# A factorization-machine tower on one Trainium2 core: layer 1 of the first half tile moved behind its layer 0, the first tile loaded in two batches, layer 0 in six products and a rest

### Which function is being tuned?

```python
e = jnp.stack([tbl_f[ids[:, f]] for f in range(39)], axis=1)   # (2048, 39, 16), float32

def _cin_layer(h, h0, W, b):
    z = jnp.einsum('bhd,bmd->bhmd', h, h0)
    z = z.reshape(z.shape[0], -1, z.shape[-1])
    return jax.nn.relu(jnp.einsum('oc,bcd->bod', W, z) + b[None, :, None])

y0 = _cin_layer(e, e, W0, b0)                         # layer 0: 39 x 39 pairs -> 128
next_hidden, direct0 = y0[:, :64, :], y0[:, 64:, :]
direct1 = _cin_layer(next_hidden, e, W1, b1)          # layer 1: 64 x 39 pairs -> 128
z = jnp.sum(jnp.concatenate([direct0, direct1], axis=1), axis=-1)
h = jnp.maximum(jnp.concatenate([z, dense_ctx], axis=1) @ W_top1 + b_top1, 0.0)
h = jnp.maximum(h @ W_top2 + b_top2, 0.0)
y = h @ W_top3
```

### What does the change do?

Layer 0 is laid out anew. Of its seven products per bank six stay, with seven spare rows (124 rows) in two of them. The first, of 117 rows, becomes a rest of 64 rows per bank; both banks of it lie over each other on 128 partitions, so that VectorE forms it in one 128x512 instruction, and TensorE takes it with two matmuls, one on partitions 0 to 63 and one on 64 to 127, into different banks. The rest has tiles of its own (`left_tiles`).

In the first tile, the gathered fields are transposed, staged, written and read back in two batches (32 fields, then 7), and layer 1 of half 0 follows on layer 0 of half 0, ahead of layer 0 of half 1. The x tiles of half 1 of that tile go into buffers that are not yet in use (`spare_head`, `spare_right`, `spare_lefts`). ScalarE issues the first writes of the hidden rows itself. Layer 0 has a PSUM accumulator for each half, where the transposes had twice as much room. Ten matmuls on constants stand ahead of TensorE's first layer 0, and fourteen behind it; they go into layer 1's accumulator, which layer 1 starts anew.

```diff
 GROUPS = 3
...
-SHIFT_BASE_STEP = [(9, 1), (24, 1), (18, 2), (24, 3), (4, 3)]
+SHIFT_BASE_STEP = [(0, 1), (3, 1), (6, 1), (0, 0), (17, 0)]
...
-X_ORDER = (0, 2, 1, 3, 4)
-XROWS = max(b + s * (GROUPS - 1) for b, s in SHIFT_BASE_STEP) + F
+X_ORDER = (3, 0, 1, 2, 4)
...
+LEFT = (NX, NX)
+LEFT_SHIFTS = (18, 19)
+LEFT_ROWS = 32
+HALF = P // NBANK
...
+SPARE = F - LEFT_ROWS
+SPARE_FROM = {0: LEFT_ROWS, 3: (LEFT_ROWS + LEFT_SHIFTS[0]) % F, 4: (LEFT_ROWS + LEFT_SHIFTS[1]) % F}
+SPARE_PAIRS = ((0, 3), (0, 4))
+ROWS0 = P0 + SPARE
+LANDED = {j: 16 * (1 + (j in SPARE_FROM)) for j in range(NX)}
+LEFT_LANDED = 16 * 2 * NBANK
...
+BATCHES = ((0, PIECES - 1), (PIECES - 1, PIECES))
+FIELDS_IN = [(lo * P // D, min(hi * P // D, F)) for lo, hi in BATCHES]
+EARLY_ROWS = {j: FIELDS_IN[0][1] - base - step * (GROUPS - 1) for j, (base, step) in enumerate(SHIFT_BASE_STEP)}
+EARLY_SPARES = [j for j, f in SPARE_FROM.items() if f + SPARE <= FIELDS_IN[0][1]]
...
-UNITS0 = [[(0, 2)], [(0, 3), (1, 3), (2, 3)], [(0, 4), (1, 4), (2, 4)]]
+UNITS0 = [[LEFT], [(0, 3), (1, 3), (2, 3)], [(0, 4), (1, 4), (2, 4)]]
...
 L1_ODD = plus(C0, C0, C1, C0)
+FIRST_L1, FIRST_L0_ODD = C0, plus(C0, C1)
...
+        x_rows0 = head_tiles[0:ROWS0]
+        left_tiles = sb("left_tiles", [P, 2, BANK])
...
+        spare_head, spare_right = t_tiles[:, 1], feat_a[:, 0:COLS]
+        spare_lefts = feat_a[:, COLS:2 * COLS].rearrange("p (a c) -> p a c", c=BANK)
...
-        ps_0 = ps("ps_0", [P, COLS])
+        ps_x = ps("ps_x", [P, COLS])
+        ps_0 = [ps(f"ps_0{h}", [P, COLS]) for h in range(HALVES)]
...
+        def left_view(i, h, side, q):
+            rows = x_dram[i]
+            shift, apart = ((0, 0), (LEFT_SHIFTS[0], LEFT_SHIFTS[1] - LEFT_SHIFTS[0]))[side]
+            return bass.AP(rows.tensor, rows.offset + shift * (D * P) + h * COLS + q * BANK,
+                           [[D * P, LEFT_ROWS], [apart * D * P, len(LEFT_SHIFTS)], [1, BANK]])
...
+                sp.wait_ge(first_staged, 1)
+                sp.dma_start(to(0, PIECES - 1), x_stage[:, 0:PIECES - 1, :]).then_inc(first_written[0], 16)
+                sp.dma_start(to(XD, AGAIN), x_stage[:, 0:AGAIN, :]).then_inc(first_written[0], 16)
+            def load_first_x():
+                def left(side):
+                    for q in range(NBANK):
+                        sp.dma_start(left_tiles[q * HALF:(q + 1) * HALF, side, :], left_view(0, 0, side, q))\
+                            .then_inc(first_left, 16)
+                def spares(j):
+                    sp.dma_start(head_tiles[P0:ROWS0, j, :], spare_view(0, 0, j)).then_inc(first_x[j], 16)
+                def part(j, begin, end):
+                    sp.dma_start(x_tiles[begin * GROUPS:end * GROUPS, j, :], x_part_view(j, begin, end))\
+                        .then_inc(first_x[j], 16)
+                sp.wait_ge(first_written[0], 32)
+                left(0)
+                for j in X_ORDER:
+                    part(j, 0, EARLY_ROWS[j])
+                for j in EARLY_SPARES:
+                    spares(j)
+                sp.wait_ge(first_written[1], 16)
+                left(1)
+                for j in X_ORDER:
+                    part(j, EARLY_ROWS[j], F)
+                    if j in SPARE_FROM and j not in EARLY_SPARES:
+                        spares(j)
...
+            def load_second_x():
+                for q in range(NBANK):
+                    for side in range(2):
+                        sp.dma_start(spare_lefts[q * HALF:(q + 1) * HALF, side, :], left_view(0, 1, side, q))\
+                            .then_inc(second_left, 16)
+                for j in X_ORDER:
+                    tile = spare_right if j == NX - 1 else spare_head[:, j, :]
...
+                sp.wait_ge(units_formed, last_use)
                 sp.wait_ge(x_written, written)
+                for side, q, view in lefts:
+                    sp.dma_start(left_tiles[q * HALF:(q + 1) * HALF, side, :], view).then_inc(left_loaded, 16)
                 for j in X_ORDER:
                     sp.dma_start(x_tiles[:, j, :], views[j]).then_inc(x_loaded[j], 16)
-            def load_s(i, h, done=None, turn=None):
+                    if j in SPARE_FROM:
+                        sp.dma_start(head_tiles[P0:ROWS0, j, :], spares[j]).then_inc(x_loaded[j], 16)
...
-            write_x(0)
-            load_x(0, 0)
-            load_s(0, 0)
-            load_x(0, 1, C0.units)
-            write_y(0, 0)
+            write_first_x()
+            load_first_x()
+            load_first_s(S_FREE[0][0])
             load_t(0, 0)
-            write_y(0, 1)
+            load_first_s(S_FREE[1][0])
+            load_second_x()
+            load_second_s(*S_FREE[0])
+            write_x(1)
+            load_x(1, 0, FIRST_L1.units)
+            load_second_s(*S_FREE[1])
             load_t(0, 1)
...
+            load_x(1, 1, L1_ODD.units)
+            write_y(1, 0)
+            load_t(1, 0)
+            load_s(1, 0, 0, L1_ODD)
...
+            def transpose_first(n, rows):
+                lo, hi = BATCHES[n]
+                begin, end = FIELDS_IN[n]
+                pe.wait_ge(first_gathered[n], 16 * (end - begin))
+                for t in range(lo, hi):
+                    lines = P if t < PIECES - 1 else LAST_PIECE
+                    last = nc.tensor.transpose(ps_x[0:lines, t * P:(t + 1) * P], rows[:, t * P:t * P + lines],
+                                               ident_sb[:])
+                last.then_inc(first_transposed if n == 0 else x_transposed, 1)
+            def keep_busy(count):
+                for _ in range(count):
+                    nc.tensor.matmul(ps_1[:, 0:BANK], ident_sb[:], w1_sb[:, 0:BANK // OUT, :],
+                                     start=True, stop=True)
+            def left_part(acc, slot, first):
+                weights = w0_sb[:, PLAIN0.index(LEFT), :]
+                for q in range(NBANK):
+                    rows = slice(q * HALF, (q + 1) * HALF)
+                    mm = nc.tensor.matmul(acc[:, q * BANK:(q + 1) * BANK], weights[rows], unit_ring[rows, slot, 0, :],
+                                          start=first, stop=False)
+                mm.then_inc(plains_used, 1)
...
+                if unit == [LEFT]:
+                    assert not last
+                    left_part(acc, slot, first)
+                    return
...
-            transpose_x(emb[0])
+            for n in range(len(BATCHES)):
+                transpose_first(n, emb[0])
             pe.wait_ge(weights_summed, 1)
             pe.wait_ge(weights_split, 1)
-            layer0(0, PROLOGUE)
-            def layer0_odd(i):
+            keep_busy(10)
+            layer0(0, PROLOGUE, 0)
+            keep_busy(14)
...
+            def layer0_odd(i, turn=L0_ODD):
+                if not (isinstance(i, int) and i == 0):
+                    pe.wait_ge(l0_evacuated, i * HALVES)
+                layer0(i, turn, 1)
...
+                pe.wait_ge(l1_evacuated, i * HALVES + 1)
+                layer1(i, turn, hook=hook, hook_at=hook_at)
...
+            def layer0_even(i):
                 pe.wait_ge(l0_evacuated, i * HALVES + 1)
...
+                layer0(i, L0_EVEN, 0)
...
-            layer1_even(0, hook=lambda: next_x(1, 1, 16 * F))
+            layer1_even(0, FIRST_L1, hook=lambda: next_x(1, 1, 16 * F), hook_at=2)
+            layer0_odd(0, FIRST_L0_ODD)
             layer0_even(0)
             layer1_odd(0)
...
+                act.wait_ge(x_staged, 1)
+                act.dma_start(x_dram[0, whole:XD], x_stage[0:LAST_PIECE, PIECES - 1, :]).then_inc(first_written[1], 16)
+            def write_y(i, h):
+                act.wait_ge(hidden_ready, 2 * i + h + 1)
+                act.dma_start(y_dram[i, h], hidden[:]).then_inc(y_written[h], 16)
...
-                nc.scalar.activation(hidden[:], ps_0[0:H1, :], ACT.Relu, bias=b0_sb[0:H1]).then_inc(hidden_ready, 1)
+                nc.scalar.activation(hidden[:], ps_0[h][0:H1, :], ACT.Relu, bias=b0_sb[0:H1]).then_inc(hidden_ready, 1)
+                if write:
+                    write_y(tile, h)
...
-            evacuate0(0, PROLOGUE, 0, 0)
+            stage_first()
+            evacuate0(0, PROLOGUE, 0, 0, write=True)
...
+            highs1(0, FIRST_L1, slice(None))
+            act.wait_ge(first_written[0], 32)
+            act.wait_ge(first_written[1], 16)
+            stage_x(1)
+            evacuate1(0, FIRST_L1, 0)
+            evacuate0(0, FIRST_L0_ODD, 0, 1, write=True)
+            highs1(0, L1_ODD, slice(0, AHEAD))
...
+            def form_left(slot, lefts):
+                nc.vector.tensor_tensor(unit_ring[:, slot, 0, :], lefts[:, 0, :], lefts[:, 1, :],
+                                        ALU.mult).then_inc(units_formed, 1)
...
-                        form(slot, granule, left, right)
+                        if unit == [LEFT]:
+                            form_left((turn.units + formed) % NUNIT, spare_lefts if left is spare else left_tiles)
+                        else:
```

(154 more changed lines are left out.)

76 lines of the change are left out of this document (45 added, 31 removed).

### What does the profiler show before the change?

The page is one execution under the profiler, slowest core; times in us unless marked ns, Lnnn a source line. Parts: engine busy times, 40 slices in busy tenths (PEclk is TensorE's granted clock), DMA queues, the critical chain, the costliest instruction groups (busy, mean ns, idle before and its releaser), DMA issues.

```text
span 1534.9 us, 14836 instructions
## 1 busy us (share of the span) xinstructions
PE 1445.9 (94%) x4384; PEld 818.7 (53%) x4384; DVE 1409.7 (92%) x1006; ACT 546.1 (36%) x452; POOL 1035.8 (67%) x643
## 2 busy tenths in 40 slices
PE   0189999999999999999999999999999999999999
PEld 0035555555555555555555555555555555555557
DVE  1068999999999999999999999999999999999972
ACT  0022434334333343334233343333233333343346
POOL 7788888888888886798888888885988860000000
PEclk9989999999999999999999999999999999999999
DMA  2478877777777877667768877676667776564500
GB/s 68 107 182 208 196 184 183 184 176 181 184 169 185 195 184 180 176 172 178 183 171 193 191 185 185 157 185 189 173 171 197 183 182 187 161 178 117 151 0 1
DMA packets 105999, 254.53 MB, mean 166 GB/s; under 512 B 19169, under 2 KB 47697, under 8 KB 105962
## 3 DMA queue, kind: packets, MB, share of 16 engines
q1 hardware_dynamic: 85530, 248.83, 62.6%
q0 software_dynamic: 20448, 5.45, 4.5%
HBM read 236.50 MB, written 17.70 MB: 166 GB/s over the span
## 4 chain that ended last, share of the span: by engine, by line
DVE 44%; PE 26%; issue 20%; DMA 5%; POOL 2%; DVEq 1%; SPq 1%; ACT 0%; POOLq 0%; ACTq 0%
DVE unit_ring L778 31%; PE ps L449 16%; DVE low_ring L817 11%; PE ps L459 7%; DMA s_tiles<-x_rows 3%; POOL emb L418 2%; DVE feat_a L862 2%; DMA x_tiles<-x_rows 2%; DVE direct_sums L855 1%; DMA y_rows<-hidden 1%; PE ps L557 0%; PE ps L559 0%; PE ps L558 0%; DVEq L796 0%; PE ps_x L559 0%
## 5 line engine op out<-in xcount | busy, mean ns | idle before, releaser
L418 POOL DMA_INDIRECT emb<-in_tbl,ids_ring x624 | 1026.6, 1645 | 190.1 <-issue 190.1
L449 PE MATMUL ps<-unit_ring,w_sb 128*128 128x512 f32 (+1 forms) x2176 | 986.4, 597 | 27.4 <-DVE unit_ring L778 25.2
L778 DVE TENSOR_TENSOR unit_ring<-s_tiles,t_tiles 128x1024 f32<-128x1024 f32 (+1 forms) x512 | 740.2, 1489 | 0.9 <-DMA s_tiles<-x_rows 0.2
L449 PEld LDWEIGHTS ps<-unit_ring,w_sb 128*128 128x128 f32 (+1 forms) x2176 | 411.7, 191 | 457.6 <-issue 413.2
L637 ACT ACTIVATE high_ring<-unit_ring 128x1536 fp32r<-128x1536 f32 (+1 forms) x256 | 323.8, 1271 | 554.0 <-DVE unit_ring L778 549.3
L817 DVE TENSOR_TENSOR low_ring<-unit_ring,high_ring 128x1536 fp32r<-128x1536 f32 (+1 forms) x256 | 381.4, 1490 | 6.3 <-ACT high_ring L637 6.3
L459 PE MATMUL ps<-high_ring,w_high 128*128 128x512 f32 x640 | 353.7, 553 | 3.6 <-DVE low_ring L817 3.6
L778 DVE TENSOR_TENSOR unit_ring<-x_tiles 117x1536 f32<-117x1536 f32 (+1 forms) x160 | 253.0, 1650 | 70.3 <-DMA x_tiles<-x_rows 70.3
L459 PE MATMUL ps<-low_ring,w_high 128*128 128x512 f32 x640 | 251.9, 394 | 0.0
L459 PE MATMUL ps<-high_ring,w_low 128*128 128x512 f32 x640 | 249.2, 389 | 0.0
L459 PEld LDWEIGHTS ps<-high_ring,w_high 128*128 128x128 f32 x640 | 120.6, 188 | 82.1 <-issue 57.2
(11 more groups left out here) (39 smaller groups left out, 196.8 us busy)
## 6 DMA issues: line engine op xcount, KB each, us to landing
s_tiles<-x_rows SPq DMA_DIRECT2D x160, 512.0 KB, 9.8
x_tiles<-x_rows SPq DMA_DIRECT2D x160, 468.0 KB
t_tiles<-y_rows SPq DMA_DIRECT2D x128, 512.0 KB, 8.1
emb<-in_tbl,ids_ring POOLq DMA_INDIRECT x624
x_rows<-x_stage SPq DMA_DIRECT2D x32, 256.0 KB, 2.4
y_rows<-hidden SPq DMA_DIRECT2D x32, 256.0 KB, 6.7
x_tiles<-in_wt SPq DMA_DIRECT2D x2, 512.0 KB, 7.5
x_rows<-x_stage SPq DMA_DIRECT2D x16, 56.0 KB, 2.0
```

The lines of the kernel that those rows point to most:

```text
L418: nc.gpsimd.indirect_dma_start(out=emb[i % EMBS][:, f * D:(f + 1) * D], out_offset=None, in_=tables[f], in_offset=bass.IndirectOffsetOnAxi ...
L449: mm = nc.tensor.matmul(acc[:, q * BANK:(q + 1) * BANK], weights[:, order.index(pair), :], unit_ring[0:rows, slot, n * len(banks) + at, :] ...
L778: nc.vector.tensor_tensor(out[:, 0:len(unit) * len(banks), :], operand(left, [a for a, _ in unit]), operand(right, [b for _, b in unit]), ...
```

### How fast was the old version?

| | before |
|---|---|
| time, median of 3 runs | 1537.43 us (1536.2 to 1538.57) |
| profiled execution, its own time | 1536.87 us |
| its span in the trace | 1534.9 us |
| PE busy | 1445.9 us (94%) |
| DVE (VectorE) busy | 1409.7 us (92%) |
| ACT busy | 546.1 us (36%) |
| POOL busy | 1035.8 us (67%) |
| memory traffic over the span | 166 GB/s |

### Did it help?

Change in run time: +0.39%.

The change made the kernel slower: 1542.65 us (1539.88 to 1545.67) against 1537.72 us (1536.2 to 1538.57), six runs each, a ratio of 1.0039 with a 95% interval of 1.0029 to 1.0048 (the quotient of the two medians is 1.0032). The profiled execution after took 1539.88 us, the shortest of its six, with a span of 1538.1 us against 1534.9 us.

The account below looks back on a forecast made before the run. VectorE was taken as the limit in the middle of the run, TensorE close behind. From 1537.4 us, 15 us came off for the steady part and 7 us for the prologue, giving 1515 us, range 1506 to 1529.

Parts of the forecast that it names:

- the prologue's term: Start of the kernel: 7 us won from loading in two batches, a changed wait in half 1 and a higher clock.
- The steady gain: Middle of the run: the rest saves VectorE 0.53 us in each of 32 halves, 17 us, of which 15 are taken.
- The first load: Prologue, x tiles of half 0: two batches land some two thirds of the load early, about 6 us off a 12.28 us wait.
- The extra loads fit: Layer 0's added loads, 0.5 MB a half, fit since the x tiles have some 35 us to arrive.
- The order: Prologue, half 1: the 11.99 us wait for x tiles goes; layer 1 waits roughly as long for hidden rows and t tiles.
- The clock: Prologue: TensorE's granted clock of 0.81 should rise with the extra matmuls, worth some 2 us.
- The slower case: About 1547 us if half-height matmuls ran in turn and first layer 1 waited some 10 us longer; slower had chance 0.04.

### Why was the prediction wrong?

**The main cause.** The forecast was 15 us won in the middle of the run and 7 us won in the prologue, 1515 us in all. The first came; the second, the prologue's term, failed by its sign. The change wins 12.8 us over twelve tiles, as it was meant to, and gives back 16.7 us in the first two: the first tile's sum stands 11.2 us later than before, and the second tile takes 5.5 us more. The largest piece is what the new layout's own loads cost at the start: with the layout alone, in the old order, the first tile's sum stood 10.9 us late. Two more are the late staging of tile 2 (8.3 us) and the new order (4 to 5 us); against them stand the two batches, with which the first full products start 5.5 us earlier than with the layout alone. The pieces overlap and do not add up exactly.

**The steady gain was right.** The prediction had VectorE as the limit, 0.53 us less of it in each half, and 15 us in all. A tile went from 86.68 to 85.62 us, 0.53 us a half. With the new layout alone, in the old order, the pace was the same 85.6 us and the kernel took 1533.04 us, so the layout is the cause. It was also right that the two half-height matmuls run side by side: their four records take 1.06 us instead of 1.72 us. The Trainium skill states in "TensorE: Matmul & The Clock Gate" (Part 3: Packing small matmuls) that matmuls at distinct row groups run concurrently; the trace agrees, with the pairs starting 7 ns apart. The layout shortens the work of both engines, and both read as full before and after; which of the two sets the pace was not separated. Afterwards the chain of waits runs through TensorE at 86%, so the next saving on VectorE alone would probably be worth little; no run tried one.

**The first load.** The prediction put 6 us on loading the first tile in two batches, taken from a wait of 12.28 us. That was a misreading: 12.28 us is how long a transfer took, and VectorE stood still for 5.19 us ahead of its first full products. Against the new layout alone the batches do start these products 5.5 us earlier (79.09 to 73.57 us), but against the kernel before it is 1.4 us (from 75.00 us). The prediction left out what the layout's own loads cost where nothing hides them: with the layout alone the first products start 4.1 us later than before and those of the second half 7.5 us later, and the first tile's sum 10.9 us later. "The extra loads fit" held only in the middle of the run.

**The order.** The prediction said that the wait for the second half's x tiles goes and one for hidden rows and t tiles comes, "roughly as long". It weighed VectorE's waits, where the difference is indeed small (17.2 us for t tiles against 13.5 us for x tiles), but left TensorE out. In the kernel before, TensorE stood still for 3.48 us and 0.93 us between the two halves of layer 0 and had the bulk of the second half's from 98.28 us on; in the new order it had no products for 14.8 us (88.07 to 102.84 us), and those of the second half came at 136.38 us, behind layer 1. With tiles 1 and 2 staged early, the old order took 1527.16 us and the changed one 1532.43 us; by their ratios to the kernel before, each measured beside it, the difference is 4.3 us. So the order costs 4 to 5 us, together with what had to go with it: the old order also had other places for two groups of loads in the queue, and none of the fourteen later constant matmuls. The order by itself was not isolated.

**The second tile.** The prediction did not look past the first tile. The reordering moved tile 2's transposes behind a layer 0, and its write went out at 216.28 us, against 202.08 us with tiles 1 and 2 staged early; everything behind it in SyncE's queue came late, and VectorE waited 6.4 us for s tiles. Staging tiles 1 and 2 early took the kernel from 1542.65 to 1532.43 us; staging tile 1 alone gave 1540.71 us, so 8.3 us belong to tile 2.

**The clock.** The 2 us for the matmuls on constants did not come: without all 24 the kernel took 1543.79 us, within the spread. They raised the granted clock to the upper level at 62.5 us, but TensorE then stood still for 5 us ahead of its first full products, and the clock was down again at 72.8 us, before they began. In all the clock stood at its lower level for some 20 us of the first 330 us, against some 10 us in the kernel before, each time around a gap in TensorE's work.

**The slower case was right by luck.** The prediction gave 0.04 to a slower kernel, at about 1547 us, if the half-height matmuls ran one after the other and the first layer 1 waited some 10 us longer for its t tiles than the old one for x. The time came near that, but the matmuls ran side by side, and the wait was 3.7 us longer.

**What stays open.** The old order with early staging still has its first tile's sum 4.6 us later than before (217.8 against 213.2 us). It waits 10.6 us for s tiles of the second half, whose place in the queue was mine; whether another place wins that back was not tried. Nor was it separated whether the layout's loads cost the start their time to issue or their traffic.

### What carries over to other kernels?

Before moving a stage forward in a start-up, ask what each engine that is full later on does in the gap that opens, not only how long one of them waits. A transfer that is free in the loop can cost its time, and the time to issue it, at the start. Read a wait from the idle time of the engine, not from the length of a transfer in the chain. In an in-order queue a late producer delays all that stands behind it, so after reordering follow each queue through the following tiles as well.

### What did the runs show of the hardware?

- Two engines that both read as full can hide a change of pace: VectorE was busy 399.69 of 400 us before and after, while a tile went from 86.68 to 85.62 us; TensorE was busy for 400.00 us both times.
- A small transfer among many is slow: the write of the first tile's last 112 rows (56 KB) took 7.28 us while the first batch's loads were in flight, against 2.36 us for a write of 192 KB with the layout alone, when no loads of x tiles were. The Trainium skill says in "DMA: Bandwidth & Descriptors" (Queues, rings and completion order) that each DMA engine takes turns between the queues that have work, packet by packet; that fits, but no run here isolates it.
- Issuing takes time too: one load took SyncE 0.46 us for 7 rows, 0.6 us for 64 rows and 0.8 to 0.9 us for 117 rows, and the twelve loads of a half's x tiles 9.2 us with the layout alone, where five took 4.8 us before.
- The granted clock fell to its lower level (1.2 GHz of 2.4) while TensorE stood still for 5 us, and again around the 2.8 us ahead of the first layer 1: that layer's first six records took 4.51 us, the next such six 2.57 us.
